# GpSimd issues the loads of keys and queries in the position stage of a transformer layer

### What is the reference?

```python
distance = pos_q[:, None] - pos_q[None, :]
pos_emb = dist_emb[MAX_POS - 1 + distance]
scores = jnp.einsum('bqhd,bkhd->bhqk', q, k) / math.sqrt(HEAD_DIM)
scores = scores + jnp.einsum('bqhd,qkd->bhqk', q, pos_emb)
scores = scores + jnp.einsum('bkhd,qkd->bhqk', k, pos_emb)
probs = jax.nn.softmax(scores, axis=-1)
...
x = x + _L0_attn_ref(_layernorm(x, axis=-1), ...)
x = x + _L0_ffn_ref(_layernorm(x, axis=-1), ...)
```

### What was edited?

All loads of keys and queries of the position stage are issued by GpSimd, which has no other work there. It waits itself for the matmuls that read the buffer last; the number, size and order of the loads stay. SyncE keeps the position tables and the stores, ScalarE only copies.

```diff
                 for half in range(2):
-                    load_keys(sp, ORDERED[0][1], half)
                     load_rising(half)
                 for t in range(PER_BLOCK):
                     load_falling(t)
-                    for half in range(2):
-                        load_queries(sp, t, half)
...
                         if m + 1 < BLOCKS:
                             copy(m + 1, step)
-                        if step % (STEPS // 2) == STEPS // 2 - 1:
-                            half = step // (STEPS // 2)
-
-                            if m + 1 in FINAL_OF_KEYS and m + 2 < BLOCKS:
-                                load_keys(act, ORDERED[m + 2][1], half)
-                            t = FINAL_OF_QUERIES.get(m, KT)
-                            if t + PER_BLOCK < KT:
-                                load_queries(act, t + PER_BLOCK, half)
+
+            @block.gpsimd
+            def _(pool):
+                for half in range(2):
+                    load_keys(pool, ORDERED[0][1], half)
+                for t in range(PER_BLOCK):
+                    for half in range(2):
+                        load_queries(pool, t, half)
+                for m in range(BLOCKS):
+                    for half in range(2):
+                        used = (half + 1) * (STEPS // 2)
+                        if m + 1 in FINAL_OF_KEYS and m + 2 < BLOCKS:
+                            pool.wait_ge(k_terms, (m + 1) * STEPS + used)
+                            load_keys(pool, ORDERED[m + 2][1], half)
+                        t = FINAL_OF_QUERIES.get(m, KT)
+                        if t + PER_BLOCK < KT:
+                            pool.wait_ge(q_terms, m * STEPS + used)
+                            load_queries(pool, t + PER_BLOCK, half)
```

### What did one profiled run look like?

The page is one execution under the profiler, slowest core; times in us unless marked ns, Lnnn a source line. Parts: engine busy times, 40 slices in busy tenths (PEclk is TensorE's granted clock), DMA queues, the critical chain, the costliest instruction groups (busy, mean ns, idle before and its releaser), DMA issues. The chain is left out here.

```text
span 5149.2 us, 125969 instructions
## 1 busy us (share of the span) xinstructions
PE 4541.3 (88%) x46208; PEld 3557.0 (69%) x46208; DVE 3592.5 (70%) x6044; ACT 3030.9 (59%) x3872; POOL 363.8 (7%) x563
## 2 busy tenths in 40 slices
PE   6758988998889987999999999999999986888774
PEld 4448888998888885666666666666666654555553
DVE  4436776776767666888888888888888863344433
ACT  3435665665566554777777777777777751222221
POOL 0000000000000000000000000000000001132343
PEclk9868887887888787999999999999999988999987
DMA  8999999999999999999999999999999985344455
GB/s 198 225 238 373 378 370 367 376 370 364 366 361 372 381 365 285 251 252 246 250 248 246 249 243 255 243 252 244 254 243 255 243 235 172 102 140 143 141 169 175
DMA packets 1533032, 1369.70 MB, mean 266 GB/s; under 512 B 287232, under 2 KB 1365632, under 8 KB 1525056
## 3 DMA queue, kind: packets, MB, share of 16 engines
q1 hardware_dynamic: 1507072, 1223.89, 77.6%
q10 hardware_dynamic: 12288, 100.69, 6.2%
q0 software_dynamic: 13440, 41.96, 2.5%
HBM read 736.03 MB, written 629.93 MB: 265 GB/s over the span
## 5 line engine op out<-in xcount | busy, mean ns | idle before, releaser
L512 DVE TENSOR_TENSOR z<-q_ps,units 128x1024 f32<-128x1024 f32 x928 | 1128.3, 1224 | 540.6 <-PE q_ps L451 373.0
L785 DVE CUSTOM_DVE_ANT_0 scores<-qk_ps,a_z 128x1024 f32<-128x1024 f32 x1024 | 1254.2, 1225 | 264.0 <-PE qk_ps L658 249.0
L483 ACT ACTIVATE units<-k_ps 128x1024 f32<-128x1024 f32 x928 | 966.5, 1056 | 684.8 <-PE k_ps L465 397.4
L744 ACT ACTIVATE probs<-scores,minus_max 128x1024 f32<-128x1024 f32 x1024 | 1171.8, 1144 | 49.4 <-DVE minus_max L785 49.4
L684 PE MATMUL pt_ps<-a_ident,probs 128*128 128x128 f32 x8192 | 1103.0, 278 | 1.2 <-ACT probs_t L751 0.6
L465 PE MATMUL k_ps<-rising,keys 96*128 96x128 bf16 x7424 | 864.2, 273 | 177.9 <-ACT units L483 136.3
L684 PEld LDWEIGHTS pt_ps<-a_ident,probs 128*128 128x128 f32 x8192 | 893.0, 141 | 158.5 <-issue 154.1
L465 PEld LDWEIGHTS k_ps<-rising,keys 96*128 96x128 bf16 x7424 | 783.6, 193 | 190.7 <-ACT units L483 148.2
L451 PE MATMUL q_ps<-falling,queries 96*128 96x128 bf16 x7424 | 864.5, 272 | 48.4 <-DVE z L512 48.0
L451 PEld LDWEIGHTS q_ps<-falling,queries 96*128 96x128 bf16 x7424 | 782.8, 193 | 61.4 <-DVE z L512 58.9
L751 ACT ACTIVATE probs_t<-pt_ps 128x512 f32<-128x512 f32 x1024 | 608.7, 594 | 338.3 <-PE pt_ps L684 338.3
(11 more groups left out here) (115 smaller groups left out, 3042.9 us busy)
## 6 DMA issues: line engine op xcount, KB each, us to landing
z_all<-z SPq DMA_DIRECT2D x928, 512.0 KB, 6.5
a_z<-z_all SPq DMA_DIRECT2D x640, 512.0 KB, 4.4
keys<-k_tiles_all ACTq DMA_DIRECT2D x312, 256.0 KB, 6.5
a_z<-z_all SPq DMA_DIRECT2D x128, 448.0 KB, 6.3
a_z<-z_all SPq DMA_DIRECT2D x128, 384.0 KB, 5.5
a_z<-z_all SPq DMA_DIRECT2D x128, 320.0 KB, 4.2
q_rows<-q_rows_all SPq DMA_DIRECT2D x768, 32.0 KB, 3.0
k_rows<-k_rows_all SPq DMA_DIRECT2D x768, 32.0 KB, 3.4
```

The lines of the kernel that those rows point to most:

```text
L483: nc.scalar.activation(to, k_ps[step % 2].rearrange("p a c -> p (a c)").rearrange("p (k r q) -> p r q k", q=QS, r=STEPS), ACT.Copy).then_i ...
L512: nc.vector.tensor_tensor(z[step % SLOTS].rearrange("p q (c k) -> p q c k", k=QS), q_ps[step % 2].rearrange("p a (q c k) -> p (a q) c k", ...
L744: nc.scalar.activation(probs[t % 2][:, :], scores[t % GT][:, :], ACT.Exp, scale=-1.0, bias=minus_max[:, t % GT:t % GT + 1]).then_inc(exp_d ...
L785: nc.vector.tensor_tensor_reduce(out=scores[t % GT][:, :], in0=qk_ps[t % 2][:, :, :].rearrange("p a k -> p (a k)"), in1=z[t][:, :], scale= ...
```

### How long did it take before?

| | |
|---|---|
| time, median of 3 | 5152.75 us (5152.21 to 5157.74) |
| the profiled execution: time, span | 5150.87 us, 5149.2 us |
| busy over the span: PE, DVE, ACT, POOL | 88%, 70%, 59%, 7% |
| position stage, first to last matmul | 338.2 to about 1970 us |
| its ScalarE copies (L483), VectorE adds (L512) | 928 of 1056 ns; 928 of 1224 ns |
| loads of keys (256 KB): issued by ScalarE, by SyncE | 312, 6.5 us to landing; 12, 6.3 us |
| loads of queries (256 KB): issued by ScalarE, by SyncE | 72, 6.8 us to landing; 24, 15.0 us |
| stores of z (512 KB), from SyncE | 928, 6.5 us to landing |
| loads of v_batch (1024 KB), by GpSimd, in the next stage | 8, 7.7 us to landing |

### What was predicted before the run?

TensorE's matmuls were taken to pace the position stage, about 1.43 us a step, if ScalarE copies in time, with a DMA floor near 1430 us. 5153 - 170 + 50 = 5033 us; predicted 5035 us, range 4985 to 5110.

### Faster or slower?

Change in run time: -1.1%.

The kernel after takes 5096.49 us (median of 4 runs, 5094.79 to 5097.14) against 5152.48 us before: ratio 0.9888, 95% interval 0.9873 to 0.9902. It is 56 us faster, about half of the forecast gain of 118 us; the time lies inside the stated range of 4985 to 5110 us, near its upper end.

What follows compares the result with a forecast made beforehand.

Steps and rivals of the forecast that it cites:

- TensorE stands because ScalarE issues instead of copying: Position stage: during ScalarE's six-load batches (4.35 us) TensorE comes to stand for 2.2 us; 62 waits, 148 us in all.
- Some 170 us go with it: Position stage: nearly all of 148 us of TensorE waits and about 30 us of clock dips go.
- Issue on GpSimd might be slow, and the keys late: Key loads: halves must land within about 12 us of last use; a slower issue on GpSimd would not quite fit.
- The strongest way to the other side: Key loads: GpSimd needs about 2 us each, 310 us new waits against 170 saved, about 5290 us; slower 0.12.
- 50 us for both costs, as the best stretches reach 410 GB/s: Position stage: growing waits for stores near the DMA floor and tight landing of keys together cost 50 us.
- The floor of 1430 us: Position stage: about 587 MB at the best stretches' 410 GB/s, put some 190 us below today's 1630.
- Some 30 us from fewer dips of the clock: Position stage: clock falls to 0.50 for about four steps after a stand; fewer dips save about 30 us.

### Why the gain was half of what was forecast

**The main cause.** In the position stage VectorE adds two terms in each of 928 steps into one of eight buffers z, and a store to HBM must empty the buffer before it is used again. Moving the issue of the loads from ScalarE to GpSimd took VectorE's waits for TensorE down by 196 us (373 to 177), and in exchange its waits for stores went up by 135 us (34 to 169), because the stage then ran into the limit of the DMA queues; it became 57 us shorter, from 1614 to 1556 us. With whole loads it moves 928 stores of 0.524 MB and 384 loads of 0.262 MB behind the first ones, 587 MB, and the DMA queues carried 369 GB/s between 500 and 1700 us before the change and 383 GB/s after it, with the 16 DMA engines busy 0.98 and 1.00 of the time. Halving the bytes of the loads and nothing else took the changed kernel from 5096.5 to 4966.6 us and VectorE's waits for stores from 169 to 17 us.

**"TensorE stands because ScalarE issues instead of copying": right.** The weight loads waited 148 us for ScalarE's copies before and 3 us after.

**"Some 170 us go with it": right in size, where the queues have room.** With loads of half the bytes the move from ScalarE to GpSimd was worth 166 us (5132.9 to 4966.6 us).

**"Issue on GpSimd might be slow, and the keys late": this did not happen.** GpSimd took 0.49 us for each DMA, ScalarE 0.61 us at the median, and six took 2.87 us against 4.35 us. The strongest way to the other side assumed 2 us for each; the trace of the kernel before already showed GpSimd taking 0.54 us at the median to issue each of its eight loads of v_batch, four times as large. Only the very first load of keys was waited for, 41 us at the stage's start, where the kernel before waited as long for a table.

**"50 us for both costs, as the best stretches reach 410 GB/s": this step failed.** The cost was 135 us of new waits for stores, and nothing for late keys. With 135 in place of 50 the forecast's sum gives 5118 us, and with 196 in place of 170 as well 5092 us; 5096 were measured. The floor of 1430 us was worked out with the rate of 4 us in which only stores were in flight (and 1430 us lies 200 us below the 1630 us of the stage, not 190). Over the stage the queues sustained 383 GB/s, also with eleven buffers (383), and 387 with SyncE as issuer. 587 MB at 384 GB/s are 1529 us, and the stage, from first to last store, took 1556 us. The forecast of 120 us off a stage of 1614 us would have needed a stage of 1494 us, 393 GB/s on average from first to last store; the kernels with whole loads reached 364 (before), 377 and 378 (after, with eight and eleven buffers) and 381 (SyncE as issuer).

The profile of the kernel before had this. Its slices show 361 to 381 GB/s over the whole stage with the queues 90% busy or more, so nothing there had sustained 410. Its view by DMA queue, 500 to 1700 us, gives stores and loads a price each (packets, MB, share of the 16 engines' time; q1 holds the stores, q10 the loads that ScalarE issues):

```profile
q1 hardware_dynamic: 107908, 362.10, 77.0%
q10 hardware_dynamic: 9595, 78.66, 20.8%
```

That is 362.10 MB in 924 us, 392 GB/s, for the stores, and 78.66 MB in 250 us, 315 GB/s, for the loads. At these rates the stage's 486.5 MB of stores take 1241 us and its 100.7 MB of loads 320 us. Together they are 1561 us (an estimate), 53 us below the 1614 us from first to last store; 57 us were gained. A window with only stores, as the one of 410 GB/s, leaves out the dearer part.

**"Some 30 us from fewer dips of the clock": not seen.** The granted clock between 500 and 1700 us was 0.82 before and 0.81 after. Where it was looked at, a stand behind the stores was followed by 0.50 just as one behind ScalarE was. The clock was 0.83 with half loads issued by ScalarE and 0.85 with SyncE as issuer; it rose further only where both kinds of stands were nearly gone, to 0.89 with half loads issued by GpSimd and to 0.90 with no loads behind the first.

The Trainium skill, page "DMA: Bandwidth & Descriptors", section "Rules for kernel authors", says that spreading DMAs over ScalarE, SyncE and GpSimd gains no bandwidth, since all use the same 16 DMA engines, and saves only the issuer's time. The runs agree: with ScalarE, GpSimd or SyncE as issuer of the loads the stage moved 369, 383 and 387 GB/s with the DMA engines busy 0.98 to 1.01 of the time, and the gain is the issue time saved, up to where the shared queues are full. The same page of the Trainium skill, section "Where 436 GB/s comes from", puts the limit between HBM and SBUF at about 358 GB/s for a core, as half of what two cores share. This kernel ran on one core and kept 383 GB/s over 1200 us, so here the measurement decides.

**Left open.** A load costs the DMA engines more time per byte than a store (330 against 395 GB/s in the kernel after), and the stores' figure is the same, 396 GB/s, in the kernel that loads nothing behind the first tiles (416.77 MB in 87.8% of 1200 us). Whether that comes from the loads' shape (16 partitions of 16 KB) or from their direction was not tried. SyncE as issuer, with the loads spread over three stores, was 17 us better than the change, and all four of its runs (5074.7 to 5085.0 us) lie below all four of the change (5094.8 to 5097.1 us); whether the issuer or the spread did it is not shown.

### What carries over to other kernels?

Before counting a removed stall as gain, take from the trace what stores and loads each cost in time of the DMA engines, and add up the stage's own mix; here the trace before the change gave 1561 us of a stage of 1614, so that of 170 us about 53 could be had. A best window of a few microseconds is no floor: look at what was in flight in it. If waits merely change their name when the issuer or the number of buffers changes, as here with eleven buffers (169 us of waits for stores became 156) and with SyncE as issuer (they became 35, and 102 us of waits for keys came up), the resource behind them is full; what helped was fewer bytes, 130 us for half of the loads.

### What did the runs show of the hardware?

A DMA share near 1 does not by itself tell that the queues are what the engines wait for: it was 0.99 at 384 GB/s with half loads, where VectorE waited 17 us for stores, and 1.00 at 383 GB/s with whole ones, where it waited 169 us. The landing time of a store tells more: 3.5 us with no loads and 4.1 us with half loads on ScalarE (4 and 8 us of waits for stores), 6.5 us before, 6.7 us with half loads on GpSimd and 7.7 us with SyncE as issuer (34, 17 and 35 us of waits), 9.5 us after and 14.0 us with three more buffers (169 and 156 us).

A DMA of 256 KB costs its issuer under a microsecond whoever it is, and GpSimd least: at the median 0.49 us on GpSimd, 0.61 us on ScalarE (up to 2.04 us), 0.78 us on SyncE between stores.
